# Layer 0 of a four-layer graph network: the mask of absent edges made by VectorE instead of GpSimd, in a new wrapping pattern of the engines' orders

## What was changed

The operation `noedge` moves from GpSimd's stream to VectorE's, with the same operands, the same two waits and the same signal. All five lists of layer 0 are replaced by new ones. On VectorE `noedge` stands between `sum.0` and `floa.1`; `norm2` stands between `row.12` and `copy.9` instead of between `row.13` and `row.14`; on TensorE the transposes `turnb` follow `turn.10` instead of `turn.12`; on SyncE the load of x goes out after two of the four `stack1` transfers instead of before all of them. The other layers and the lists of layer 1 are unchanged.

```diff
 ORDERS_0 = {
     "pe": """
...
-        score.9+1 turn.6+1 score.10+1 project.1+1 turn.7+1 v.1+2 score.11+1 turn.8+1 score.12+1 mix.0+1 turn.9+1
-        score.13+1 mix.1+1 turn.10+1 turn.11+1 score.14+1 score.15+1 turn.12+1 turnb.0+1 turnb.1+1 mix.2+1
-        score.16+1 score.17+1 turn.13+1 up.0+1
+        mix.1+2 score.13+2 turn.9+2 score.14+2 turn.10+2 turnb.0+2 turnb.1+2 turn.11+2 score.15+2 turn.12+2
+        score.16+2 mix.2+2 score.17+2 turn.13+2 up.0+2 score.18+2 score.19+2 turn.14+2 up.1+2 up.2+2 turn.15+2
...
     "dve": """
-        row.15+1 flob.0+1 flob.1+1 row.16+1 row.17+1 copy.12+1 mask.0+1 copy.14+1 lo.0+1 lo.1+1 stats1.0+1
...
-        copy.2 row.6 mixlo.1 row.7 copy.4 row.8 qlo.3+1 row.9 x1.0 row.10 x1.1 copy.7 stats2.0 row.11 row.12
-        copy.9 row.13 norm2.0 row.14
+        row.12+2 norm2.0+2 copy.9+2 row.13+2 row.14+2 flob.0+2 row.15+2 flob.1+2 row.16+2 row.17+2 copy.12+2
+        mask.0+2 copy.14+2 stats1.0+2 row.18+2 row.19+2 lo.0+2 lo.1+2 norm1.0+2 lo.2+2 row.20+2 row.21+2 lo.3+2
+        copy.17+2 copy.19+2 floa.0+2 row.22+2 row.23+2 sum.0+2 noedge.0+2 floa.1+2 row.24+2 row.25+2 copy.22+2
...
+        copy.2+1 qlo.2+2 row.7+1 qlo.3+2 x1.0+1 row.8+1 copy.4+1 x1.1+1 row.9+1 stats2.0+1 copy.7+1 row.10+1
+        row.11+1
     """,
     "pool": """
-        hi.6+1 hi.7+1 res.0+1 rstd2.0 noedge.0 hi.0 hi.1 addb2.0 rstd1.0 hi.2 hi.3 hi.4 hi.5
+        res.0+1 rstd2.0 addb2.0 hi.0 hi.1 rstd1.0 hi.2 hi.3 hi.4 hi.5 hi.6 hi.7
     """,
     "sp": """
-        stack0.0+2 stack0.1+2 stack0.2+2 stack0.3+2 store.0+2 loadx.0+1 loadadj.0+1 storeedge.0+2 stack1.0+1
-        stack1.1+1 stack1.2+1 stack1.3+1
+        stack0.0+2 stack0.1+2 stack0.2+2 stack0.3+2 loadadj.0+1 store.0+2 storeedge.0+2 stack1.1+1 stack1.3+1
+        loadx.0+1 stack1.0+1 stack1.2+1
     """,
 }
...
                     elif k == "res":
...
-                    elif k == "noedge":
-                        adj_loaded.wait(pool, g, 16)
-                        no_edge_stored.wait(pool, g - 1, 16)
-                        pool.tensor_scalar(edge_b[:], adj_sb[:], 0.0, MASKED, ALU.is_equal, ALU.mult)\
-                            .then_inc(no_edge_made.of(g), 1)
...
                         dve.tensor_scalar(bias[s][:], adj_sb[:], 0.0, MASKED, ALU.is_le, ALU.mult)\
                             .then_inc(bias_made.of(g), 1)
+                    elif k == "noedge":
+                        adj_loaded.wait(dve, g, 16)
+                        no_edge_stored.wait(dve, g - 1, 16)
+                        dve.tensor_scalar(edge_b[:], adj_sb[:], 0.0, MASKED, ALU.is_equal, ALU.mult)\
+                            .then_inc(no_edge_made.of(g), 1)
```

More of the change, by code:

```diff
@@ L88 @@
     "pe": """
[L89 to L93, removed]
@@ L94 @@
-        score.2+1 spread.0+1 turn.31+2 spread.1+1 score.3+1 score.4+1 turn.0+1 mix.6+2 mix.7+2 turn.1+1
-        score.5+1 turn.2+1 score.6+1 qk.3+2 score.7+1 turn.3+1 v.0+2 turn.4+1 score.8+1 project.0+1 turn.5+1
-        score.9+1 turn.6+1 score.10+1 project.1+1 turn.7+1 v.1+2 score.11+1 turn.8+1 score.12+1 mix.0+1 turn.9+1
-        score.13+1 mix.1+1 turn.10+1 turn.11+1 score.14+1 score.15+1 turn.12+1 turnb.0+1 turnb.1+1 mix.2+1
-        score.16+1 score.17+1 turn.13+1 up.0+1
+        mix.1+2 score.13+2 turn.9+2 score.14+2 turn.10+2 turnb.0+2 turnb.1+2 turn.11+2 score.15+2 turn.12+2
@@ new lines @@
+        score.16+2 mix.2+2 score.17+2 turn.13+2 up.0+2 score.18+2 score.19+2 turn.14+2 up.1+2 up.2+2 turn.15+2
+        turn.16+2 up.3+2 up.4+2 up.5+2 mix.3+2 score.20+2 score.21+2 up.6+2 score.22+2 turn.17+2 up.7+2
+        score.23+2 turna.0+2 turn.18+2 turn.19+2 down.0+2 turna.1+2 down.1+2 turn.20+2 score.24+2 turn.21+2
+        score.25+2 turn.22+2 qk.0+2 score.26+2 score.27+2 turn.23+2 qk.1+2 score.28+2 mix.4+2 turn.24+2 mix.5+2
+        score.29+2 turn.25+2 down.2+2 turn.26+2 score.30+2 score.31+2 turn.27+2 down.3+2 turn.28+2 score.0+1
@@ L99 @@
+        score.1+1 turn.29+2 v.0+2 score.2+1 turn.30+2 turn.31+2 spread.0+1 mix.6+2 score.3+1 mix.7+2 score.4+1
+        spread.1+1 turn.0+1 turn.1+1 score.5+1 qk.2+2 turn.2+1 score.6+1 score.7+1 qk.3+2 turn.3+1 project.0+1
+        turn.4+1 score.8+1 project.1+1 turn.5+1 score.9+1 turn.6+1 score.10+1 v.1+2 turn.7+1 score.11+1 turn.8+1
+        mix.0+1 score.12+1
     """,
     "act": """
-        copy.8+2 exp.11+2 exp.12+2 copy.10+2 copy.11+2 exp.13+2 fhib.0+2 fhib.1+2 exp.14+2 exp.15+2 exp.16+2
@@ L102 @@
[L102 to L106, removed]
@@ L107 @@
-        copy.3+1 val.0+2 copy.5+1 exp.7+1 copy.6+1 exp.8+1 exp.9+1 exp.10+1 val.1+2
+        exp.12+2 copy.10+2 fhib.0+2 copy.11+2 fhib.1+2 exp.13+2 exp.14+2 exp.15+2 exp.16+2 copy.13+2 exp.17+2
+        gelu.0+2 gelu.1+2 copy.15+2 copy.16+2 gelu.2+2 gelu.3+2 exp.18+2 exp.19+2 gelu.4+2 gelu.5+2 gelu.6+2
+        fhia.0+2 gelu.7+2 exp.20+2 exp.21+2 exp.22+2 copy.18+2 fhia.1+2 raw.0+2 copy.20+2 copy.21+2 exp.23+2
+        exp.24+2 qhi.0+2 copy.23+2 qhi.1+2 exp.25+2 square.0+2 copy.25+2 exp.26+2 exp.27+2 exp.28+2 copy.26+2
@@ L108 @@
+        exp.29+2 exp.30+2 exp.31+2 copy.28+2 wide.0+1 exp.0+1 copy.30+2 copy.31+2 exp.1+1 exp.2+1 raw.1+2
+        val.0+2 mixhi.0+1 copy.0+1 mixhi.1+1 qhi.2+2 exp.3+1 copy.1+1 qhi.3+2 exp.4+1 exp.5+1 copy.3+1 exp.6+1
+        exp.7+1 copy.5+1 exp.8+1 copy.6+1 val.1+2 exp.9+1 exp.10+1 copy.8+1 exp.11+1
     """,
     "dve": """
-        row.15+1 flob.0+1 flob.1+1 row.16+1 row.17+1 copy.12+1 mask.0+1 copy.14+1 lo.0+1 lo.1+1 stats1.0+1
-        row.18+1 lo.2+1 lo.3+1 norm1.0+1 row.19+1 sum.0+1 row.20+1 floa.0+1 floa.1+1 copy.17+1 row.21+1 edge.0+1
@@ L112 @@
-        sum.1+1 edge.1+1 row.22+1 lo.4+1 copy.19+1 row.23+1 row.24+1 lo.5+1 lo.6+1 row.25+1 row.26+1 lo.7+1
-        qlo.0+1 qlo.1+1 copy.22+1 row.27+1 sum.2+1 row.28+1 copy.24+1 row.29+1 row.30+1 row.31+1 copy.27+1 inv.0
-        edge.2+1 row.0 row.1 sum.3+1 copy.29+1 row.2 scale.0 row.3 row.4 qlo.2+1 edge.3+1 row.5 scale.1 mixlo.0
-        copy.2 row.6 mixlo.1 row.7 copy.4 row.8 qlo.3+1 row.9 x1.0 row.10 x1.1 copy.7 stats2.0 row.11 row.12
-        copy.9 row.13 norm2.0 row.14
+        row.12+2 norm2.0+2 copy.9+2 row.13+2 row.14+2 flob.0+2 row.15+2 flob.1+2 row.16+2 row.17+2 copy.12+2
@@ new lines @@
+        mask.0+2 copy.14+2 stats1.0+2 row.18+2 row.19+2 lo.0+2 lo.1+2 norm1.0+2 lo.2+2 row.20+2 row.21+2 lo.3+2
+        copy.17+2 copy.19+2 floa.0+2 row.22+2 row.23+2 sum.0+2 noedge.0+2 floa.1+2 row.24+2 row.25+2 copy.22+2
+        lo.4+2 lo.5+2 row.26+2 row.27+2 lo.6+2 qlo.0+2 qlo.1+2 sum.1+2 lo.7+2 row.28+2 row.29+2 edge.0+2
+        copy.24+2 edge.1+2 row.30+2 row.31+2 copy.27+2 inv.0+1 sum.2+2 edge.2+2 row.0+1 sum.3+2 copy.29+2
+        row.1+1 row.2+1 edge.3+2 scale.0+1 row.3+1 scale.1+1 row.4+1 row.5+1 mixlo.0+1 mixlo.1+1 row.6+1
```

## What the kernel has to compute

```python
def _L0_gnn_ref(x, adj_matrix, edge_attr_matrix, ln1_g, ...):
    nx = _ln(x, ln1_g, ln1_b)
    q = (nx @ wq + bq).reshape(b, s, H, HD).transpose(0, 2, 1, 3)   # k, v alike
    adjf = adj_matrix.astype(jnp.float32)
    bias = jnp.where(adj_matrix > 0, 0.1 * edge_attr_matrix * adjf, -jnp.inf)[:, None]
    scores = jnp.einsum('bhqd,bhkd->bhqk', q, k) / np.sqrt(HD) + bias
    attn = jax.nn.softmax(scores, axis=-1)
    out = jnp.einsum('bhqk,bhkd->bhqd', attn, v)
    out = out.transpose(0, 2, 1, 3).reshape(b, s, d)
    x1 = residual + (out @ wo + bo)
    n2 = _ln(x1, ln2_g, ln2_b)
    mlp = jax.nn.gelu(n2 @ w1 + b1, approximate=False) @ w2 + b2
    return x1 + mlp

x = _L0_gnn_ref(x, adj, adj, ...)      # 8 heads, MLP
x = _L1_gnn_ref(x, adj, ...)           # 8 heads, masked where adj == 0
x = _L2_gnn_ref(x, adj, ...)           # 1 head, masked where adj == 0
x = _L3_gnn_ref(adj, adj, x, ...)      # gated means over 4 edge labels
```

## The kernel as it stood

| | before |
|---|---|
| time, median of 3 (lowest to highest) | 3482.2 us (3481.19 to 3487.58) |
| the profiled execution: its time, its span | 3479.2 us, 3477.6 us |
| busy share of the span: TensorE, VectorE, ScalarE, GpSimd | 87%, 70%, 55%, 16% |
| TensorE, VectorE, ScalarE and GpSimd busy from 100 to 1130 us | 955.22, 872.30, 754.32, 273.43 us of 1030 |
| granted TensorE clock from 100 to 1130 us, of full speed | 0.96 |
| load of x in layer 0 and 1, issue to landing | 3.9 us, 512 KB |
| GpSimd's residual add from x_sb | 2.38 us |

### Its profile

How to read it: one execution, slowest core, us unless ns; L and a number is a source line. 1 busy time by engine, 2 the same in 40 slices (tenths; PEclk the granted TensorE clock), 3 DMA queues, 4 the chain that set the end, 5 groups by cost and what they waited for, 6 DMA issues and landing times. The chain is left out here.

```text
span 3477.6 us, 68687 instructions
## 1 busy us (share of the span) xinstructions
PE 3016.2 (87%) x25224; PEld 2593.4 (75%) x25224; DVE 2430.6 (70%) x5405; ACT 1930.0 (55%) x4008; POOL 540.7 (16%) x433
## 2 busy tenths in 40 slices
PE   4899999999998967999999969999597788779777
PEld 4688877888887856888888857888586667658666
DVE  3888888888888745999999964555446455555655
ACT  3777777777776736999999953333322222222122
POOL 2222232222222210000000001111100110110011
PEclk9999999999999988999999989999798899889888
DMA  4334343333343204555555521221301101110110
GB/s 123 81 80 104 106 108 81 80 80 96 104 110 88 62 30 124 130 128 132 131 132 135 129 72 58 67 68 64 113 31 48 48 6 42 48 48 0 48 48 12
DMA packets 198036, 277.89 MB, mean 80 GB/s; under 512 B 23056, under 2 KB 105616, under 8 KB 197776
## 3 DMA queue, kind: packets, MB, share of 16 engines
q1 hardware_dynamic: 197776, 274.44, 29.2%
HBM read 98.20 MB, written 41.94 MB: 40 GB/s over the span
## 5 line engine op out<-in xcount | busy, mean ns | idle before, releaser
L822 DVE CUSTOM_DVE_ANT_0 l_prob<-l_score_bank,l_bias 128x512 f32<-128x512 f32 x1024 | 692.4, 685 | 125.3 <-PE l_score_bank L629 90.9
L719 ACT ACTIVATE l_prob<-l_prob,l_low 128x512 f32<-128x512 f32 x1024 | 732.3, 719 | 61.2 <-DVE l_low L822 57.4
L636 PE MATMUL l_turn_bank<-l_ident,l_prob 128*128 128x128 f32 x4096 | 613.0, 275 | 9.8 <-DVE l_probT L830 4.3
L636 PEld LDWEIGHTS l_turn_bank<-l_ident,l_prob 128*128 128x128 f32 x4096 | 487.9, 141 | 108.3 <-issue 36.4
L725 ACT ACTIVATE l_probT<-l_turn_bank 128x512 f32<-128x512 f32 x640 | 378.7, 594 | 170.1 <-PE l_turn_bank L636 141.3
L629 PE MATMUL l_score_bank<-l_stack 128*128 128x512 f32 x1024 | 450.7, 465 | 18.1 <-DMA l_stack<-l_parts 13.6
L830 DVE COPY l_probT<-l_turn_bank 128x512 f32<-128x512 f32 x384 | 263.6, 686 | 42.8 <-PE l_turn_bank L636 42.5
L649 PE MATMUL l_mix_bank<-l_probT,l_value 128*32 128x128 f32 x8192 | 281.1, 283 | 0.2 <-ACT l_value L790 0.2
L649 PEld LDWEIGHTS l_mix_bank<-l_probT,l_value 128*32 128x32 f32 x8192 | 217.5, 113 | 49.8 <-issue 45.2
L629 PEld LDWEIGHTS l_score_bank<-l_stack 128*128 128x128 f32 x1024 | 188.4, 193 | 56.6 <-issue 28.0
L213 PE MATMUL l_bank<-l_wdh,l_feats 128*128 128x512 f32 x256 | 108.5, 424 | 137.6 <-PEq L202 137.6
(11 more groups left out here) (287 smaller groups left out, 7497.5 us busy)
## 6 DMA issues: line engine op xcount, KB each, us to landing
l_stack<-l_parts SPq DMA_DIRECT2D x1024, 128.0 KB, 2.4
l_adj<-adj SPq DMA_DIRECT2D x34, 1024.0 KB, 7.0
l_x_sb<-x SPq DMA_DIRECT2D x50, 512.0 KB, 3.9
l_bias<-no_edge SPq DMA_DIRECT2D x34, 512.0 KB, 4.7
x<-l_xres SPq DMA_DIRECT2D x32, 512.0 KB, 3.1
l_hid_in<-x_t SPq DMA_DIRECT2D x18, 512.0 KB, 7.7
no_edge<-l_edge SPq DMA_DIRECT2D x16, 512.0 KB, 8.1
x_t<-l_hid_t SPq DMA_DIRECT2D x16, 512.0 KB, 3.1
```

The lines of the kernel that those rows point to most:

```text
L636: mm = pe.transpose(turn_bank[:, n % 2, b * P:(b + 1) * P], prob[:, n % 4, b * P:(b + 1) * P], ident[:])
L719: act.activation(prob[:, n % 4], prob[:, n % 4], ACT.Exp, bias=low[s][:, column(i):column(i) + 1], scale=-1.0, accum_out=total[s][:, colum ...
L822: dve.tensor_tensor_reduce(prob[:, n % 4], score_bank[:, n % SCORES], bias[s][:, q], -HEAD_SCALE, 3e38, ALU.add, ALU.min, low[s][:, column ...
```

## Expected

TensorE, busy 955 of 1030 us, was taken as the bound, nearly all the rest one wait. Returns of 69.7, 28 and 7 us, less 15 for new waits, net 90 us: 3392 us, range 3360 to 3435.

## Measured

New time over old: 0.9829, so faster.

The changed kernel takes 3424.56 us (median of 4, 3420.37 to 3426.59) against 3482.81 us of the kernel before: ratio 0.9829, 95% interval [0.9812, 0.9846]. That is 58 us faster, where 90 was forecast; 3424.56 lies inside the range.

What follows compares the result with a forecast made beforehand.

Steps and rivals of the forecast that it cites:

- The wait and its cause: Layer 0, 100 to 1130 us: TensorE waits 69.7 us for the second normalization, which GpSimd's mask seems to exclude; all returns.
- The gross gain: On TensorE's path: 69.7 us of waits, 28 us of clock and 7 us outside the stretch, before the charge.
- the clock behind it: After each TensorE wait the granted clock is 0.50, then 0.87, costing about 2 us; 14 times, 28 us more.
- a graph outside the stretch: A graph or so outside 100 to 1130 us was to add 7 us of gain.
- VectorE's new load: VectorE gains one mask, put at the 1.2 us of its sister from the same tile, and loses 5.5 us.
- The price of the new orders: Waits opened by the new order, charged at 1 us a graph, 15 us.
- The rival on the slower side: GpSimd's residual add, behind the later x load, delays the normalization 7 us a graph or more: 3515 us; slower 0.05.
- The chances: Chances given for the changed kernel's outcome: faster 0.92, same 0.03, slower 0.05.

## Looking back

### Why the prediction was right, and where it was too large

**The wait and its cause: right.** The prediction read three rows together: the wait of 5.0 us a graph, a normalization that took 1785 ns a tile where its twin took 401, and GpSimd busy in the same 4 us; it concluded that mask and normalization exclude each other. Their collision is the main cause of the measured outcome: 69.7 us of waits between 100 and 1130 us, none after the change. With the mask still on GpSimd but started only after the normalization, the kernel took 3402.96 us instead of 3482.48, and the normalization 408 ns a tile. With the mask put back on GpSimd inside the changed kernel, it took 3490.18 instead of 3424.56, with 13 waits of up to 4.9 us between 100 and 1070 us. With the mask moved and everything else left as it was, it took 3377.54. One of the four tiles was held for 5.95 us, to the end of GpSimd's instruction; the others ran at full speed. That four tiles at the mean take 7.1 us, just as long as the mask, is chance, though the prediction took it as a sign: the first tile began 1.3 us after the mask, and the other three followed behind its end.

The Trainium skill, on the page "SBUF — State Buffer" (Who interferes with whom), says that VectorE and GpSimd share one pair of SBUF ports as an exclusive lock, held for the whole instruction, and that VectorE's `tensor_scalar` can need it. The trace agrees: the held tile ended 0.15 us after GpSimd's mask. The page also says that a VectorE instruction with at most one SBUF input, outside the two-port modes, is left alone. The kernel whose mask was held back until after the normalization agrees: its score rows and copies kept 684 and 682 ns, while the bias mask, a `tensor_scalar` from SBUF to SBUF that now met GpSimd's mask, rose from 1218 to 3413.

**The gross gain: right.** The sum gave 69.7 us for the wait, 28 for the clock behind it and 7 for a graph outside the stretch, 104.7 us. The move alone gained 104.9. By graph it is 73.99 - 67.51 = 6.48 us over 15 steps, 97 us, and the granted clock rose from 0.96 to 1.00. Of the 6.48 us, 4.9 were idle time of TensorE, as the wait's 5.0 said, and 1.6 were busy time, where 2 was put down for the clock; 5.5 us came from an earlier start of the first graph's normalization. So the mechanism is right, and that the sum meets the measurement within 0.2 us is luck.

**VectorE's new load: right.** The mask costs it 1217 ns where 1.2 us was said, and no wait of TensorE followed from it in the kernel with the move alone.

**The price of the new orders: the term that was too small.** "I charge 1 us a graph, 15 us, for waits that the new order opens" was a flat charge, not read from the orders. They cost 47.0 us, 3424.56 against 3377.54 with the move alone. Most of it is one thing: TensorE's score 16 needs head 0 of the second stack group, and the new queue sends heads 1 and 3 and the load of x ahead of it. Sending head 0 first gives 38.2 us back (3386.33 us); the waits for the stack fall from 25.2 to 4.6 us. They had been 1.8 us a graph, nearly twice the charge. Two things were not charged at all. Behind six of these waits the granted clock fell from 1.00 to 0.50, about 0.7 us a graph of longer busy time; the prediction had counted just such a loss behind the old wait, but none behind the new ones. And the start of the layer was 6.7 us later. The 8.8 us that remain between that kernel and the one with the move alone go mostly to the start too: the first graph's second normalization begins at 144.9 us instead of 137.5. Which places of the new orders do that was not tried.

**The rival on the slower side: right place in the code, wrong victim.** It had seen that the load of x moved behind two stack transfers, and feared for the residual add that waits for x. That add was in time: TensorE waited nowhere for the normalization any more. The one that came late was the stack behind the load: the same line of the diff, read from the other side.

**The chances: too sure.** The gain of 58 us is 1.7% of the time, under the 2% from which a kernel is called faster here, so the outcome is "same", to which 0.03 was given. The range did not support that: its upper end, 3435 us, is a gain of 1.4%.

### What to carry to other kernels

When the same instruction has two mean durations in one kernel, look at its median and maximum and at what GpSimd does in that moment: here a VectorE instruction of 0.4 us was held to the end of one of 7.1 us there, and moving or delaying that one gained 105 or 80 us, though GpSimd was busy for only 16% of the span. A wait of several us hides the waits that would come next; before its whole price is booked as gain, ask of each new queue order what the consumer needs first. When a change moves work and reshuffles orders, try the move by itself: here it was worth 105 us, and the reshuffle gave 47 of them back.

### What the runs showed of the hardware beyond this

- A short wait of TensorE can cost its clock as well, but does not always. In the changed kernel a wait of 2.05 us for the stack, ended at 440.88 us, left the clock at 1.00, and that wait cost only itself. A wait of 2.48 us, ended at 583.24, was followed by 0.50. Between 145 and 1140 us the clock fell behind six of the waits for the stack, of 1.81 to 3.82 us; so the length of the wait alone does not decide it. The windows behind the two waits, two of each:

```profile
440.00:442.00 2.00, 1.12 (x28) 0.89 (x32) 0.59 (x1) 1.38 (x4) 0.00 (x0) 1.00 0.55 132
442.00:444.00 2.00, 2.00 (x25) 1.58 (x15) 0.71 (x3) 1.42 (x3) 0.00 (x0) 1.00 0.00 0
583.00:585.00 2.00, 1.76 (x29) 1.43 (x33) 0.70 (x2) 0.80 (x3) 0.00 (x0) 0.66 0.22 52
585.00:587.00 2.00, 2.00 (x18) 1.44 (x11) 0.00 (x0) 0.33 (x2) 0.00 (x0) 0.50 0.00 0
```

- VectorE met GpSimd in other places too, and in neither the kernel before nor the changed one is a wait of TensorE put down to that. The `tensor_tensor` that makes the low part of the hidden tile from two SBUF tiles took 0.68 us alone, 1.04 to 1.08 beside one of GpSimd's casts, and 2.9 beside GpSimd's add of 128 x 1024, in the kernel before and in the one with the move alone. In the changed kernel it takes 684 ns throughout, but half the tiles of the first normalization now run beside a cast and take 0.70 to 0.82 us instead of 0.40. The `tensor_tensor` before and after, 100 to 1130 and 100 to 1070 us:

```profile
L875 DVE TENSOR_TENSOR l_hidden<-l_gelu,l_hidden 128x512 fp32r<-128x512 f32 x104 | 106.5, 1055 | 18.6 <-POOL l_hidden L611 18.6
L871 DVE TENSOR_TENSOR l_hidden<-l_gelu,l_hidden 128x512 fp32r<-128x512 f32 x104 | 69.0, 684 | 0.0
```

- A two-operation `tensor_scalar` from int32 to bf16 over 128 x 2048 took 7.10 us on GpSimd and 1.22 on VectorE, 5.8 times as fast.
